# Four projections moved between the score fills where one head group hands over to the next

**Profile.** The page is one execution under the profiler, slowest core; times in us unless marked ns, Lnnn a source line. Parts: engine busy times, 40 slices in busy tenths (PEclk is TensorE's granted clock), DMA queues, the critical chain, the costliest instruction groups (busy, mean ns, idle before and its releaser), DMA issues. The chain is left out here.

```text
span 1767.8 us, 32007 instructions
## 1 busy us (share of the span) xinstructions
PE 1646.9 (93%) x10959; PEld 1273.1 (72%) x10959; DVE 1112.4 (63%) x1898; ACT 709.1 (40%) x1483; POOL 819.2 (46%) x808
## 2 busy tenths in 40 slices
PE   5788999997889999999999999999999999979999
PEld 4444444456778878878878878878878878867887
DVE  6877788324866766676676676676576576544333
ACT  4435556751155145145245235335325325432221
POOL 4087999400643553553453453364354354134331
PEclk9989999999999999999999999999999999989999
DMA  6440000001110000000000010001001001012101
GB/s 128 55 67 3 2 2 2 3 14 35 41 31 13 19 25 19 19 25 19 19 25 19 13 31 19 13 20 30 8 18 36 1 18 55 1 48 66 42 14 48
DMA packets 36054, 47.05 MB, mean 27 GB/s; under 512 B 11757, under 2 KB 18125, under 8 KB 35901
## 3 DMA queue, kind: packets, MB, share of 16 engines
q1 hardware_dynamic: 35922, 45.11, 10.5%
HBM read 37.56 MB, written 2.10 MB: 22 GB/s over the span
## 5 line engine op out<-in xcount | busy, mean ns | idle before, releaser
L1566 DVE TENSOR_TENSOR ptnl<-ps,ptnh 128x512 fp32r<-128x512 f32 (+1 forms) x320 | 204.0, 638 | 136.2 <-ACT ptnh L1484 130.2
L1484 ACT ACTIVATE ptnh<-ps 128x512 fp32r<-128x512 f32 (+1 forms) x320 | 177.8, 556 | 268.6 <-PE ps L1410 265.9
L71 PE MATMUL ps<-xth,wh 128*128 128x512 f32 (+1 forms) x560 | 225.6, 403 | 5.7 <-POOL wl L2027 4.1
L73 PE MATMUL ps<-xth,wl 128*128 128x512 f32 (+1 forms) x560 | 222.8, 398 | 0.0
L72 PE MATMUL ps<-xtl,wh 128*128 128x512 f32 (+1 forms) x560 | 222.7, 398 | 0.0
L1554 DVE TENSOR_REDUCE negm<-ps 128x1 f32<-128x768 f32 (+3 forms) x224 | 183.5, 819 | 34.6 <-PE ps L1388 32.0
L71 PE MATMUL ps<-ptnh,vh 128*128 128x256 f32 x576 | 183.7, 319 | 10.7 <-DVE ptnl L1566 10.2
L1656 POOL TENSOR_SCALAR pshort<-pshort,rinv 128x128 f32<-128x128 f32 (+3 forms) x64 | 34.4, 537 | 277.0 <-DVE rinv L1591 277.0
L73 PE MATMUL ps<-ptnh,vl 128*128 128x256 f32 x576 | 161.3, 280 | 0.0
L72 PE MATMUL ps<-ptnl,vh 128*128 128x256 f32 x576 | 160.7, 279 | 0.0
L718 ACT ACTIVATE pt<-ps 128x512 f32<-128x512 f32 x226 | 131.4, 596 | 70.8 <-PE ps L509 45.2
(11 more groups left out here) (225 smaller groups left out, 3870.0 us busy)
## 6 DMA issues: line engine op xcount, KB each, us to landing
raw<-in_w SPq DMA_DIRECT2D x48, 256.0 KB, 2.6
raw<-in_wo SPq DMA_DIRECT2D x32, 256.0 KB, 2.6
qstack<-qpart SPq DMA_DIRECT2D x40, 128.0 KB, 5.3
raw<-in_gate_main SPq DMA_DIRECT2D x10, 256.0 KB, 2.7
raw<-in_up_main SPq DMA_DIRECT2D x10, 256.0 KB, 2.8
raw<-in_down_main SPq DMA_DIRECT2D x10, 256.0 KB, 2.6
resid<-in_x SPq DMA_DIRECT2D x4, 512.0 KB, 5.4
out<-resid SPq DMA_DIRECT2D x8, 256.0 KB, 2.0
```

What stands on the lines that cost most here:

```text
L71: pe.matmul(out, lh, rh, start=first, stop=False)
L73: return pe.matmul(out, ll, rh, start=False, stop=last)
L1484: nc.scalar.activation(ptnh[:, i % PT_RING, 0:w], ps[:, b, 0:w], ACT.Copy).then_inc(high_ready, 1)
L1566: nc.vector.tensor_tensor(ptnl[:, i % PT_RING, 0:w], ps[:, b, 0:w], ptnh[:, i % PT_RING, 0:w].bitcast(F32), ALU.subtract).then_inc(low_rea ...
```

**Timings so far.**

- median of 3 runs: 1765.18 us (1763.39 to 1767.66)
- profiled execution, its own time: 1769.56 us
- span in the profile: 1767.8 us
- TensorE matmuls busy: 1646.9 us (93%)
- VectorE busy: 1112.4 us (63%)
- ScalarE busy: 709.1 us (40%)
- GpSimd busy: 819.2 us (46%)
- TensorE granted clock, mean: 0.981

**Task.**

```python
q = (hidden_states @ wq.T).reshape(bsz, q_len, H, HD).transpose(0, 2, 1, 3)
k = (hidden_states @ wk.T).reshape(bsz, q_len, KV, HD).transpose(0, 2, 1, 3)
v = (hidden_states @ wv.T).reshape(bsz, q_len, KV, HD).transpose(0, 2, 1, 3)
q = q * cos + _rotate_half(q) * sin
k = k * cos + _rotate_half(k) * sin
scores = jnp.einsum('bhqd,bhkd->bhqk', q, k) / math.sqrt(HD)
scores = scores * scale + causal
probs = jax.nn.softmax(scores.astype(jnp.float32), axis=-1)
attn = jnp.einsum('bhqk,bhkd->bhqd', probs, v)
return attn.transpose(0, 2, 1, 3).reshape(bsz, q_len, H * HD) @ wo.T
```

**Modification.** Projections 8 to 11 of the next group leave the last two pairs (four projections stay beside each) and go between the next group's first four score fills, in PSUM banks 6 and 7. Score fills 4 to 7 stand beside the first pair; before, fills 4 and 5 stood ahead of the handover's last output and 6 and 7 beside the first pair. The first two score fills no longer wait for all ten rotations but for four and six. The splits of the output weights move from ahead of the first pair to behind it.

```diff
--- before.py
+++ after.py
@@ -1106,8 +1106,17 @@
 AHEAD = 3
 NPAIR, NUNIT, NHEADS = len(PAIRS), len(UNITS), 2 * len(PAIRS)
 NCHUNK, NFILL = 2 + G1, NB * (2 + G1)
+NFIRST = NFILL - 4
 ROT_STEPS = 4 + 9
 NTOK = len(PAIRS) // 2
+
+
+def last_projections():
+
+    out = [("qknext", 0), ("vturn", 0), ("proj", NFIRST), ("vturn", 1)]
+    for n in range(1, 4):
+        out += [("qknext", n), ("proj", NFIRST + n)]
+    return out
 
 
 def group_steps(more):
@@ -1118,11 +1127,11 @@
         main[j].append(("av", u))
         if u + 2 < NUNIT:
             main[j].append(turns[u + 2])
-    out = [("wo", i) for i in range(G1)] + turns[:2]
+    out = turns[:2]
     for j in range(NPAIR):
         side = []
         if j + AHEAD < NPAIR:
-            side += [("qk", 2 * (j + AHEAD)), ("qk", 2 * (j + AHEAD) + 1)]
+            side += [("qk", n) for n in range(4 if j == 0 else 2 * (j + AHEAD), 2 * (j + AHEAD) + 2)]
         q, r = divmod(j, 4)
         if r == 0 and q:
             side.insert(0, ("out", 2 * q - 2))
@@ -1130,15 +1139,17 @@
         if more and 4 <= j < 4 + W_RING:
             side.append(("w", j - 4))
         if more and j >= NPAIR - 2:
-            half = NFILL // 2
+            half = NFIRST // 2
             for f in range((j - NPAIR + 2) * half, (j - NPAIR + 3) * half):
                 side.append(("proj", f))
                 if f % NB == NB - 1 and f // NB + W_RING < NCHUNK:
                     side.append(("w", f // NB + W_RING))
         out += interleave(main[j], side)
+        if j == 0:
+            out += [("wo", i) for i in range(G1)]
     out.append(("out", NTOK - 2))
     if more:
-        out += [("vturn", 0), ("vturn", 1)] + [("qknext", n) for n in range(2 * AHEAD)]
+        out += last_projections()
     out.append(("out", NTOK - 1))
     return out
 
@@ -1146,11 +1157,11 @@
 def first_steps():
 
     out = [("w", c) for c in range(W_RING)]
-    for f in range(NFILL):
+    for f in range(NFIRST):
         out.append(("proj", f))
         if f % NB == NB - 1 and f // NB + W_RING < NCHUNK:
             out.append(("w", f // NB + W_RING))
-    return out + [("vturn", 0), ("vturn", 1)] + [("qknext", n) for n in range(2 * AHEAD)]
+    return out + last_projections()
 
 
 BANK_KINDS = ("turn", "vturn", "out")
@@ -1235,6 +1246,10 @@
 
         def length(j):
             return PAIRS[j][0] + 1
+
+        def proj_bank(f):
+
+            return ps[:, f % 4 if f < NFIRST else 6 + f % 2, :]
 
         def pbuf(n):
 
@@ -1358,13 +1373,15 @@
                     pe.wait_ge(rope_read, g * 10 + (f - 3))
                 elif f < 8:
                     pe.wait_ge(vt_ready, g * 2 + (f - 5))
+                elif f < NFIRST + 2:
+                    pe.wait_ge(o_low, g * NPAIR + 1)
                 else:
-                    pe.wait_ge(rope_read, g * 10 + (f - 5))
+                    pe.wait_ge(rope_read, g * 10 + (f - 3))
                 if b == 0:
                     pe.wait_ge(w_split, g * CHUNKS + (c + 1))
                 for d in range(DT):
                     w = (wh[:, c % W_RING, d * P:(d + 1) * P], wl[:, c % W_RING, d * P:(d + 1) * P])
-                    last = products(pe, bank(f % 4), w, (xth[:, d, b * BLK:(b + 1) * BLK], xtl[:, d, b * BLK:(b + 1) * BLK]),
+                    last = products(pe, proj_bank(f), w, (xth[:, d, b * BLK:(b + 1) * BLK], xtl[:, d, b * BLK:(b + 1) * BLK]),
                                     d == 0, d == DT - 1)
                 last.then_inc(proj_filled, 1)
 
@@ -1375,8 +1392,7 @@
                 if n >= 2:
                     pe.wait_ge(exp_ready, g * NHEADS + (n - 1))
                 else:
-                    pe.wait_ge(rope_read, g * 10 + 10)
-                    pe.wait_ge(vt_ready, g * 2 + 2)
+                    pe.wait_ge(rope_read, g * 10 + (2 * n + 4))
                 pe.wait_ge(kq_ready, g * 10 + (2 * h + 4))
                 q = (qth[:, h, t * P:(t + 1) * P], qtl[:, h, t * P:(t + 1) * P])
                 out = qk_banks(n)
@@ -1416,6 +1432,8 @@
                 t = PAIRS[j][0]
                 if k == 0:
                     pe.wait_ge(o_low, g * NPAIR + max(1, j))
+                    if j < 2:
+                        pe.wait_ge(rope_read, g * 10 + 10)
                 pe.wait_ge(low_ready, split_count(("turn", u), g) + 1)
                 for kk in range(k, min(k + 2, t + 1)):
                     c = 2 * P * (kk - k)
@@ -1533,7 +1551,7 @@
                 if r >= 2 or not isinstance(gg, int):
                     dve.wait_ge(kq_ready, gg * 10 + (r - 1))
                 cols = slice(f % NB * BLK, (f % NB + 1) * BLK)
-                src = bank(f % 4)
+                src = proj_bank(f)
                 nc.vector.scalar_tensor_tensor(out=rota[:, r % 2, :], in0=src, scalar=c, in1=cos[:, cols], op0=ALU.mult, op1=ALU.mult)
                 nc.vector.scalar_tensor_tensor(out=rotb[0:64, r % 2, :], in0=src[64:128, :], scalar=c, in1=sin[64:128, cols],
                                                op0=ALU.mult, op1=ALU.mult)
```

**Forecast.** TensorE was taken as the limit, idle mainly at handovers: 22 us of waits less 4 us of new ones, plus 2 to 3 us of clock, about 20 us off 1765.2, so 1745 us, range 1738 to 1759.

**After the run.** The kernel now needs 0.59% more time.

| | before | changed kernel |
|---|---|---|
| median of 7 runs | 1765.18 us (1763.03 to 1768.90) | 1776.02 us (1773.42 to 1781.19) |
| ratio to before | | 1.0059, 95% interval 1.0042 to 1.0076 |
| span in the profile | 1767.8 us | 1773.9 us |
| matmuls busy | 1646.9 us | 1647.5 us |
| TensorE granted clock, mean | 0.981 | 0.977 |

The profiled execution of before took 1769.56 us, more than its median, so the two traces stand 6.1 us apart and not 10.8. The part ahead of the change also varies: layer 1's first projection starts between 449.8 and 453.4 us in the eight traces of this case.

A forecast was written before the change was run, and what follows sets the result against it.

The forecast's parts named there:

- The long waits should be hidden: TensorE's handover waits on exponentials (14.9 us), an output addition (4.6 us) and the last rotation (2.6 us) would be hidden.
- I allow 3 to 5 us of new waits: New waits at the second short fill, the eighth fill and the last two pairs; 4 us taken off 22.
- keeps up: GpSimd still had gaps of 0.77 us before a rotation's split, so it would keep pace.
- 2 to 3 us of clock on average: TensorE's granted clock, 0.89 in four of eight handover windows, would give back 2 to 3 us, at most 7.
- The strongest way to the other side: Turns wait 3.5 us a group for output-weight splits on GpSimd, first-pair fills 0.5 us: 1777 us; slower, chance 0.06.

**Why the prediction was wrong.**

I forecast a gain of 20 us, to 1745 us; the kernel became 10.8 us slower, 1776.0 us. Some words for what follows: a score fill is one block of scores that TensorE writes to PSUM, 32 in a group, taken two by two as 16 pairs; a turn transposes a pair's probabilities on TensorE once GpSimd has normalized them; an output addition is VectorE's, and it frees the bank of an output; a handover is where one group's steps end and the next one's begin.

- **The main cause.** The change moves score fills 4 and 5 from ahead of the handover's last output into the first pair. The third pair's first turn needs both of them normalized, and between fill 5 and that turn TensorE has 2.2 us of work, while maximum, exponential, reciprocal and normalization take 5.2 us. So TensorE stands 3.08 us ahead of that turn in each of the eight groups, 24.7 us in all. With fill 4 moved up behind the first turn, fill 5 behind the second, and the rest of the change kept, that wait fell to 0.43 us and the kernel took 1755.5 us, 20.5 us less than the changed kernel and 10.3 us less than before. With fills 4 and 5 late, the splits as in the change and the projections as before, the 3.08 us wait stood there as well and the kernel took 1813.0 us.

- **"The long waits should be hidden": right.** The 14.9 us on exponentials, 4.6 us on an addition and 2.6 us on a rotation, 22.1 us together, are gone from the trace. With late fills in both, the kernel with the projections between the fills took 1776.0 us and the one with all of them beside the last pairs 1813.0 us. The interleaving is worth 37.0 us there. That is more than waits alone: of the 41.0 us between the two traces 18.9 us are idle time, and for the rest the same number of matmuls is busy less long, at a mean granted clock of 0.977 against 0.966.

- **"I allow 3 to 5 us of new waits": the step that failed.** The forecast took 4 us for all the waits that the new order would bring. I counted only the waits of a score fill for the exponential two fills back. The second consumer of a fill, the turn behind its normalization, was not followed. Waits on normalizations went from 1.9 to 27.8 us, and a second one grew: VectorE had the last rotation ahead of the last output's addition, so that the second turn of a group waits 1.1 us for it, 7.8 us in all against 1.8 us. New waits were about 32 us, not 4. Waits on the turned probabilities' low parts fell by 4.5 us, which I had not counted. The trace of the kernel before could have told: its chain from fill 5's end to the normalized pair is 6.1 us (1042.86 to 1048.94 us in the group at 1030), against 2.2 us of work left once the fill stands beside the first pair.

- **GpSimd "keeps up": it did ahead of the late turn, not behind it.** Ahead of the 3.08 us wait it stood idle for 6.90 us. Behind it, GpSimd works without a pause of more than 0.2 us, mostly on the splits of the output weights, until the fifth pair is normalized, and the first turn of that pair starts 10.8 to 11.0 us behind the third pair's first turn with the clock at 0.79 over 8 us, and 10.6 to 10.8 us behind it where useless matmuls had kept the clock at 1.00.

- **"2 to 3 us of clock on average" back: the clock fell instead, but that is not the main cause.** Before, the granted clock was 0.79 over the 8 us behind fill 2 in four of eight handovers. Such a group is 1.5 us longer (137.6 against 136.1 us from handover to handover). How many there are seems to differ from launch to launch: of 13 executions of the kernel before on one chip, those with a mean clock of 0.986 took 1763 us and those with 0.981 took 1769 to 1772 us. In the changed kernel the clock falls in all eight groups, at the 3.08 us wait or within 1 us behind it, with 0.79 in six windows of 8 us and 0.58 or 0.59 in two. The Trainium skill, "TensorE: Matmul & The Clock Gate", section "HAM oscillation — how this bites in real kernels", describes this pattern, a wait that recurs in a loop and lets each next stretch begin at the low clock. The trace agrees in that the low level follows the wait eight times of eight, though in three of them the first matmuls still ran at the full clock. The price needs a row of its own, however. Twelve matmuls of no use in the wait brought all eight windows back to 1.00, and the time stayed: 1774.6 against 1776.0 us, with overlapping intervals, and 8.8 us above the kernel before at a mean clock as high as its own. The groups with 0.79 last 137.3 us and the filled ones 137.2 us, because GpSimd is busy with the splits of the output weights and holds the fifth pair's turn. Only the two groups with the deeper fall, 138.5 us, lost 1.2 us each. With those splits one pair later, the same filler was worth 9.7 us (1784.1 against 1774.4 us), 1.0 us a group in the traces. There the splits run after TensorE's fills instead of beside them; that this is the reason is argued from the timelines.

- **The strongest way to the other side: the right size for the wrong reason.** I gave 1777 us, for turns that wait 3.5 us a group behind the splits of the output weights. That came within 1 us of the time by luck. The wait is 3.08 us, but GpSimd was idle for 6.90 us before the normalization and split nothing. With the splits put back ahead of the first pair the wait grew to 5.1 us and the kernel took 1793.8 us. I gave that whole side a chance of 0.06, though the chain of the same work was there to be added up.

- **The balance of the trace.** From 440 to 1480 us TensorE's listed waits are 38.1 us before and 42.9 us after: 4.8 us more, where I had forecast 18 us less. One value product waits 0.34 us in each group of both traces. From the first to the seventh of these waits, six groups, it is 819.6 us before (579.64 to 1399.25) and 826.2 us after (579.41 to 1405.57), so a group went from 136.6 to 137.7 us. Those 6.5 us make up the 6.1 us between the two spans, as the first group, where the 2.63 us wait for the last rotation fell away, is 0.5 us shorter than before. Most of the rest of the 10.8 us lies between the profiled execution of the kernel before and its median, and was not taken apart.

**What to carry to other kernels.**

When a producer is moved later in an in-order list, follow every consumer of it to the end of its chain, and compare the chain's length with the work of the limiting engine that is left in between: here 5.2 us against 2.2 us. The Trainium skill, "Perfetto Trace Analysis", section "Optimization Strategy", says to find what blocks the limiting engine and to make that dependency start sooner; starting fill 5 sooner gained 20.5 us over the changed kernel, and filling the gap with useless matmuls gained nothing that could be told. A change that bundles a reordering with a good interleaving is worth taking apart, as the good half was hidden here by the other: it made the kernel 37.0 us faster with fills 4 and 5 late, and with them early the kernel is 10.3 us faster than before.

**What the runs showed of the hardware that was not expected.**

A low granted clock after a wait has no fixed price. The same filler, which kept the window at 1.00, changed the time by 1.4 us, within the intervals, where another engine held the next turn, and by 9.7 us with that engine's work placed one pair later, where 1.0 us a group shows between the late turn and the fifth pair's. And waits of the same 3.08 us left the clock at 0.79 of full over 8 us in six groups and at 0.58 or 0.59 in two; before, waits of 1.0 and 0.8 us left it at 0.79 in four handovers and at 1.00 in the other four.
